# Two attention phases of a hybrid block: another order of the opening and of the row maxima

**Profile.** One profiled execution on the slowest core, in us unless ns is written; L12 is line 12 of the kernel. 1 busy time (PEld: TensorE's weight loads), 2 busy tenths in 40 slices (PEclk: granted clock), 3 DMA queues, 4 the chain that ended last, 5 costly groups with the idle time before them and its releaser, 6 DMA issues. The chain is left out here.

```text
span 3056.4 us, 49947 instructions
## 1 busy us (share of the span) xinstructions
PE 2784.0 (91%) x16000; PEld 1535.2 (50%) x16000; DVE 2319.8 (76%) x4431; ACT 2384.6 (78%) x4982; POOL 2267.3 (74%) x1681
## 2 busy tenths in 40 slices
PE   3477877769999999999999997999999999999988
PEld 2122222345555555555555554666666666666653
DVE  6599999959999999999999975555555555555549
ACT  4454445439999999999999984999999999999950
POOL 1399999829999999999999992666666666666630
PEclk7799999979999999999999997999999999999989
DMA  2466566425555555555555530000000000000000
GB/s 80 123 166 163 155 161 162 126 57 136 136 133 135 127 133 135 135 131 129 135 133 132 130 94 1 1 1 1 1 1 1 1 1 1 1 1 1 1 1 31
DMA packets 67256, 244.06 MB, mean 80 GB/s; under 512 B 12337, under 2 KB 23601, under 8 KB 66482
## 3 DMA queue, kind: packets, MB, share of 16 engines
q1 hardware_dynamic: 66994, 240.87, 31.2%
HBM read 234.93 MB, written 5.90 MB: 79 GB/s over the span
## 5 line engine op out<-in xcount | busy, mean ns | idle before, releaser
L1192 POOL TENSOR_TENSOR p_lo<-p,p_hi 128x768 f16<-128x768 f32 x864 | 1420.5, 1644 | 449.9 <-ACT p L1012 446.4
L1083 DVE TENSOR_REDUCE max_parts<-max_ps 128x1 f32<-128x384 f32 x1728 | 947.5, 552 | 536.4 <-PE max_ps L823 512.0
L1011 ACT ACTIVATE p_hi<-s_ps,escale 128x384 f16<-128x384 f32 x1728 | 1008.6, 584 | 145.5 <-PE s_ps L811 83.9
L1012 ACT ACTIVATE p<-s_ps,escale 128x384 f32<-128x384 f32 x1728 | 1003.0, 580 | 0.0
L823 PE MATMUL max_ps<-xT_hi,q_hi 128*128 128x384 f16 x1728 | 570.5, 331 | 33.5 <-DVE max_parts L1083 26.0
L809 PE MATMUL s_ps<-q_hi,xT_hi 128*128 128x384 f16 x1728 | 565.9, 327 | 7.6 <-ACT p L1012 4.2
L842 PE MATMUL pv_ps<-p_hi,tok_hi 128*128 128x384 f16 x1728 | 563.9, 326 | 3.2 <-POOL p_lo L1192 0.7
L810 PE MATMUL s_ps<-q_lo,xT_hi 128*128 128x384 f16 x1728 | 563.7, 326 | 0.0
L811 PE MATMUL s_ps<-q_hi,xT_lo 128*128 128x384 f16 x1728 | 563.7, 326 | 0.0
L844 PE MATMUL pv_ps<-p_hi,tok_lo 128*128 128x384 f16 x1728 | 563.3, 326 | 0.0
L843 PE MATMUL pv_ps<-p_lo,tok_hi 128*128 128x384 f16 x1728 | 563.3, 326 | 0.0
(11 more groups left out here) (206 smaller groups left out, 3057.4 us busy)
## 6 DMA issues: line engine op xcount, KB each, us to landing
rows<-rows_dram SPq DMA_DIRECT2D x384, 384.0 KB, 5.1
dx_rows<-rows_dram SPq DMA_DIRECT2D x256, 256.0 KB, 4.1
dx_rows<-rows_dram SPq DMA_DIRECT2D x64, 128.0 KB, 2.9
xin<-in_xin SPq DMA_DIRECT2D x1, 2304.0 KB
xres<-in_xin SPq DMA_DIRECT2D x2, 1152.0 KB, 6.9
out<-out_sb SPq DMA_DIRECT2D x8, 256.0 KB, 2.0
wqkvT<-in_wqkvT SPq DMA_DIRECT2D x1, 1536.0 KB, 6.3
rows_dram<-delta SPq DMA_DIRECT2D x2, 576.0 KB, 5.6
```

What stands on the lines that cost most here:

```text
L1011: nc.scalar.activation(p_hi[:, n % PR, j, :], src, ACT.Exp, scale=sc).then_inc(exp_hi, 1)
L1012: nc.scalar.activation(p32[:, n % PR, j, :], src, ACT.Exp, scale=sc).then_inc(exp_in, 1)
L1083: nc.vector.tensor_reduce(mxp[:, M % 2, i, c:c + 1], mps[:, n % 2, 0:W], AX.X, ALU.max).then_inc(mx_part, 1)
L1192: nc.gpsimd.tensor_tensor(p_lo[:, n % PR], p32[:, n % PR], p_hi[:, n % PR], ALU.subtract).then_inc(lo_in, 1)
```

**Old kernel.**

| what | value |
|---|---|
| median of 3 runs | 3053.03 us (3049.4 to 3057.26) |
| profiled execution | 3058.16 us, span 3056.4 us |
| TensorE busy | 2784.0 us, 91% of the span |
| VectorE busy | 2319.8 us, 76% |
| ScalarE busy | 2384.6 us, 78% |
| GpSimd busy | 2267.3 us, 74% |

**Task.**

```python
x = x + _L0_conv_ref(_gn(x), ...)              # group norm, 1x1 conv, two selective scans, 1x1 conv
t = _to_tokens(x)                              # (2, 2304, 128)
t = t + _L1_attn_ref(_ln_t(t), w_qkv, w_out, b_out)
t = t + _L1_ffn_ref(_ln_t(t), ...)             # top-2 of 8 experts

# _L0_conv_ref ends in
y = jnp.einsum('bldn,bln->bld', h, Cm) + Dp * xt      # Cm = xt @ WC ("C" below)
# _L1_attn_ref, 8 heads:
scores = jnp.einsum('bhid,bhjd->bhij', q, k) * d ** (-0.5)
A = jax.nn.softmax(scores, axis=-1)
z = jnp.einsum('bhij,bhjd->bhid', A, v)
return z.transpose(0, 2, 1, 3).reshape(B, N, h * d) @ w_out + b_out
```

**Change tried.** The opening, with and without the scan: the token sums go through four PSUM banks (`s_ps` and `max_ps`) and no longer wait for the bank two blocks back; only the maxima of turn 0 are found there; the transposes' evictions, the first queries and the f16 copies of the tokens stand at other places of the loop; of C only the first block is made. The maxima of turn 1 are found in turn 0, and those that follow in turns 1 to 3 at 24 a turn, so that from turn 4 on the maxima run two turns ahead as before (`RAMP`). The maximum of the next turn goes into its queries later in turns 0 to 2 (`ROW_AT`, `WHOLE_AT`). The blocks 1 to 5 of C are made at the end of turns 7, 15, 23, 31 and 39, in `misc_ps`. The phase without a scan has one small exponential ahead of `take_row(0)`.

```diff
-MLEAD = 2
-OPEN = [[(m, c) for m in range(MLEAD) for c in range(NC) if max(m, c) == j] for j in range(NC)]
+RAMP = {0: (3, 3, 3, 3, 2, 2, 2, 0, 0), 1: (3, 3, 3, 3, 3, 3, 2, 2, 2), 2: (3, 3, 3, 3, 3, 3, 2, 2, 2),
+        3: (3, 3, 3, 3, 3, 3, 2, 2, 2)}
+ROW_AT = {0: 8, 1: 8, 2: 6}
+WHOLE_AT = {0: 7, 1: 7, 2: 5, 3: 3}
...
+def maxima_of(T, kp):
+    per = RAMP.get(T, (2,) * KP)
+    first = NT + sum(sum(RAMP[x]) for x in range(min(T, len(RAMP)))) + NT * max(T - len(RAMP), 0) + sum(per[:kp])
+    return [divmod(n, NT) for n in range(first, min(first + per[kp], NF * NT))]
...
+    def ybank(k):
+        return (sps, mps)[k % 4 // 2][:, k % 2, 0:W]
...
 # TensorE, opening
-            for k in range(NQ + 4):
+            for k in range(2 * NQ):
                 if k < NQ:
                     token_sum(k)
                 if 2 <= k < NQ + 2:
                     turn_tokens(k - 2)
-                if k >= 4:
-                    if is_turn(k - 4) and k < LEAD + 4:
-                        project(k - 4 - LEAD)
-                    for M, c in OPEN[k - 4]:
-                        for i in range(TC):
-                            maxima(M, TC * c + i)
-                    if scan:
-                        rows_c(k - 4)
+                if 5 <= k < LEAD + 5:
+                    project(k - 5 - LEAD)
+                if k >= NQ:
+                    for i in range(TC):
+                        maxima(0, TC * (k - NQ) + i)
+                if scan and k == LEAD + 5:
+                    rows_c(0, pvps[:, 0])
...
 # TensorE, turns
-                    if kp == 4 and is_turn(T + 1):
+                    if kp == ROW_AT.get(T, 4) and is_turn(T + 1):
                         max_row(T)
...
+                    if scan and kp == KP - 1 and T % TU == TU - 1 and T + 1 < NF:
+                        pe.wait_ge(o_in, T)
+                        rows_c(T // TU + 1, misc)
+                    heads = maxima_of(T, kp)
                     for j in range(2):
                         if is_turn(T):
                             scores(T, 2 * kp + j)
-                        if is_turn(T + MLEAD):
-                            maxima(T + MLEAD, 2 * kp + j)
+                        for M, kt in heads[j:j + 1]:
+                            maxima(M, kt)
...
+                    for M, kt in heads[2:]:
+                        maxima(M, kt)
...
 # VectorE, turns
-                if is_turn(T + 1):
-                    whole_max(T + 1)
                 for kp in range(KP):
+                    if kp == WHOLE_AT.get(T, 0) and is_turn(T + 1):
+                        whole_max(T + 1)
```

More of the change, by code:

```diff
@@ L588, in _ @@
                     own_times_b(n + 6)
-def opening_place(turn, c):
-    return TC * [x for part in OPEN for x in part].index((turn, c))
+def maxima_of(T, kp):
+    per = RAMP.get(T, (2,) * KP)
+    first = NT + sum(sum(RAMP[x]) for x in range(min(T, len(RAMP)))) + NT * max(T - len(RAMP), 0) + sum(per[:kp])
+    return [divmod(n, NT) for n in range(first, min(first + per[kp], NF * NT))]
 def attention_phase(nc, m, s, b, scan, dram):
@@ L735, in project @@
                 F = T + LEAD
-                if T >= 2:
+                if T >= 3:
                     pe.wait_ge(o_in, T - 1)
@@ L743, in project @@
                     pe.wait_ge(xlo, F + 1)
+                if scan and T > 0 and T % TU == 0:
+                    pe.wait_ge(c_in, T // TU + 1)
                 w = slice((F // NC) * P, (F // NC + 1) * P)
@@ L770, in max_row @@
                 R = T + 1
-                if scan and T >= 1:
+                if T == 1:
+                    pe.wait_ge(o_in, 1)
+                elif scan and T >= 2:
                     pe.wait_ge(y_in, T)
@@ L785, in output @@
                 F = T - 1
-                if T + 1 < NF:
+                if T == 1 and scan:
+                    pe.wait_ge(y_in, 1)
+                elif T == 1:
+                    pe.wait_ge(ql_in, T + LEAD + 1)
+                elif T + 1 < NF:
                     pe.wait_ge(row_in, T + 2)
@@ L813, in maxima @@
             def maxima(M, kt):
-                n = place(M, kt)
+                n = M * NT + kt
                 c, i = divmod(kt, TC)
@@ L818, in maxima @@
                     pe.wait_ge(qh_in, M + 1)
-                if M < MLEAD:
+                if M == 0:
                     pe.wait_ge(xhi, c + 1)
@@ L822, in maxima @@
                     pe.wait_ge(mx_part, n - 1)
+                else:
+                    pe.wait_ge(t_in, 4)
                 nc.tensor.matmul(mps[:, n % 2, 0:W], q_hi[:, M % RING, i * P:(i + 1) * P],
@@ L834, in weighted_sum @@
                     if scan:
-                        pe.wait_ge(c_in, NC)
+                        pe.wait_ge(c_in, 1)
                 if kt == 0 and F < PV:
@@ L848, in token_sum @@
             def token_sum(k):
-                if k >= 2:
-                    pe.wait_ge(t_in, k - 1)
+                if k >= 4:
+                    pe.wait_ge(t_in, k - 3)
                 for r in range(TC):
-                    o = sps[:, k % 2, r * P:(r + 1) * P]
+                    o = ybank(k)[:, r * P:(r + 1) * P]
                     at = slice((TC * k + r) * P, (TC * k + r + 1) * P)
@@ L868, in turn_tokens, with rows_c @@
                 mm.then_inc(x_ps, 1)
[L870 to L874, removed]
+            def rows_c(c, bank):
+                nc.tensor.matmul(bank[:, 0:W], s["cw"][:, 1, :], xt1[:, c * W:(c + 1) * W],
                                  start=True, stop=True).then_inc(c_ps, 1)
-            for k in range(NQ + 4):
+            for k in range(2 * NQ):
                 if k < NQ:
@@ L955, in take_row, with take_c @@
                 nc.scalar.copy(q_hi[0:1, R % RING, :], misc[0:1, 0:W]).then_inc(row_in, 1)
+            def take_c(c, bank):
+                act.wait_ge(c_ps, c + 1)
+                nc.scalar.copy(csb[:, c * W:(c + 1) * W], bank[:, 0:W]).then_inc(c_in, 1)
             act.wait_ge(const_in, 1)
-            for k in range(NQ + 4):
+            for k in range(2 * NQ):
                 if k < NQ:
@@ L962, in _ @@
                                          bias=eps[:]).then_inc(std_in, 1)
-                if 2 <= k < NQ + 2:
-                    j = k - 2
+                if 3 <= k < NQ + 3:
+                    j = k - 3
                     act.wait_ge(x_ps, j + 1)
@@ L973, in _ @@
                     last.then_inc(xh_in, 1)
+                if 6 <= k < LEAD + 6:
+                    take_q(k - 6)
+                if k >= NQ:
+                    j = k - NQ
                     act.wait_ge(const_in, 2)
@@ L976, in _ @@
                     nc.scalar.copy(tok_hi[:, three(j), :], xh[:, three(j), :]).then_inc(hi_in, 1)
[L977 to L983, removed]
+                if scan and k == LEAD + 6:
+                    take_c(0, pvps[:, 0])
             if scan:
                 decay(0)
+            else:
+                act.wait_ge(rstd_in, NQ)
+                nc.scalar.activation(tstd[:, 0:1], eps[:], ACT.Exp)
+            take_row(0)
             for T in range(NF + 1):
@@ L997, in _ @@
                         nc.scalar.copy(z[:, F % 2, :], pvps[:, F % PV, 0:W]).then_inc(z_in, 1)
-                    if kp == 4 and is_turn(T + 1):
+                    if kp == ROW_AT.get(T, 4) and is_turn(T + 1):
                         take_row(T + 1)
+                    if scan and kp == KP - 1 and T % TU == TU - 1 and T + 1 < NF:
+                        take_c(T // TU + 1, misc)
                     if scan and kp == 5 and is_turn(T - 1) and T % TU == 0:
@@ L1086, in whole_max @@
             def whole_max(R):
-                v.wait_ge(mx_part, place(R, NT - 1) + 1)
+                v.wait_ge(mx_part, (R + 1) * NT)
                 nc.vector.tensor_reduce(mx_sb[:, R % 2, :], mxp[:, R % 2], AX.X, ALU.max).then_inc(mx_in, 1)
@@ L1106, in _ @@
                     nc.vector.tensor_tensor(tk[:, three(k), :],
-                                            sps[:, k % 2, 0:W].rearrange("p (r c) -> p r c", r=TC), row(0),
+                                            ybank(k).rearrange("p (r c) -> p r c", r=TC), row(0),
                                             ALU.add).then_inc(t_in, 1)
@@ L1132, in _ @@
                                             xT_hi[:, j * W:(j + 1) * W], ALU.subtract).then_inc(xlo, 1)
[L1133 to L1141, removed]
+                if 6 <= k < LEAD + 6:
+                    low_q(k - 6)
+                if k >= NQ:
+                    for i in range(TC):
+                        part_max(0, TC * (k - NQ) + i)
+            v.wait_ge(mneg_in, 1)
+            whole_max(0)
             for T in range(NF + 1):
-                M = T + MLEAD
-                if is_turn(T + 1):
-                    whole_max(T + 1)
                 for kp in range(KP):
+                    if kp == WHOLE_AT.get(T, 0) and is_turn(T + 1):
+                        whole_max(T + 1)
+                    heads = maxima_of(T, kp)
                     for j in range(2):
-                        if is_turn(M):
```

(6 more changed lines are left out.)

**After the run.** New time over old: 0.9973, so close to no change.

| | before | after |
|---|---|---|
| median, 8 runs each | 3053.55 us | 3045.19 us (3042.65 to 3050.37) |
| profiled execution's span | 3056.4 us | 3045.1 us |

The ratio after to before is 0.9973, 95% interval 0.9962 to 0.9984: the kernel is faster by 8.4 us, where 19 were forecast.

A forecast was written before the change was run, and what follows sets the result against it. Openings were taken as chains of small steps between engines, turns as bound by TensorE. 38 us saved in the openings less 19 returned in the turns gave about 19 us: 3034 us predicted, between 3019 and 3047.

The forecast's parts named there:

- the forecast of 38 us for the two openings: Both openings, first token sum to first scores: some 20 us saved in the first and 18 in the second.
- The second opening was priced at 18 us: Opening of the phase without the scan: no C but otherwise the same order as the first, so 18 us saved.
- Eighteen maxima fewer: First opening: halving its 36 maxima, about 0.6 us each on VectorE, gives about 10 us.
- Five blocks of C: First opening: taking out five of six blocks, about 1.3 us of TensorE each, gives about 6 us.
- Earlier token sums and shorter stalls: First opening: token sums that run ahead, and shorter stalls, give about 4 us.
- the price in the turns: Turns: moved work returns partly, about 14 us with the scan and about 5 us without, 19 in all.
- turn 0 was put at 2 us: Turn 0 with the scan: it waits for its late row, 2 us.
- turns 1 to 3 at 7.5: Turns 1 to 3 with the scan: bound by VectorE, they lose about 2.5 us each.
- five blocks of C at 5: Turns with the scan: five blocks of C made there cost about 1 us each.
- The reason given for turns 1 to 3: With the scan: six more maxima, 3.3 us a turn, exceed VectorE's 1.5 us of slack, so VectorE bounds these turns.
- 18 matmuls and two or three late rows: Turns without the scan, VectorE busy only 129 of 240 us: these cost about 5 us.
- The strongest way to the other side: Late maxima stall each first scan turn 6 us or more, openings give only 20: about 3064 us; slower had chance 0.10.

**Why the prediction was right in direction and more than twice too large.**

The kernel became faster by 8.4 us (0.9973 of before, 0.9962 to 0.9984); 19 were forecast, from 3053 to 3034 us. The time lay within the forecast range, near its upper end. The main cause of the gain is the two openings, each from the first token sum of an attention phase to its first scores: they lost 16.1 and 13.6 us in the profiles, 29.8 in all. The first turns (a turn is one head with 384 queries) and the five turns with a block of C (the factor of the scan's output) gave 19.7 us of it back, which leaves 10.1 us in that pair of profiles.

**What failed: the forecast of 38 us for the two openings.** 29.8 were measured.

- The second opening was priced at 18 us from the first one's 20, although it makes no C. The forecast's own terms, 10 us for the maxima and 4 for the sums, make 14; 13.6 were measured. This is the largest slip, 4.4 us, and needed no run to see. The kernel after's second opening took 44.2 to 46.2 us in the profiles of kernels that kept its order, so the slip may be up to 2 us larger.
- Eighteen maxima fewer were put at 10 us an opening, from 0.6 us each. With the maxima of turn 1 put back into the openings these grew by 8.0 and 9.6 us. TensorE's clock differed under the token sums of the first; counted from the last token sum, both openings grew by 9.3 us.
- Five blocks of C were put at 6 us, at 1.3 us a block. With all of C in the opening again it grew by 4.2 us. The 1.3 us had been read where TensorE's granted clock was 0.50; three of the blocks put back stood at clock 1.00 and took 0.64 us each. The turns then got 3.8 us shorter: the move is worth nothing that shows.
- Earlier token sums and shorter stalls were put at 4 us. What is left of the measured saving, when the parts above are taken off, is 2.6 us in the first opening (16.1 less 9.3 and 4.2) and 4.3 in the second (13.6 less 9.3); no run has this part alone, and the new places of the evictions, the first queries and the f16 copies are in it too. The reason was wrong for the banks: no sum had waited for one. Of the sums of the six blocks of tokens, 0 to 5, that of block 3 in the first opening began 10.4 us after the first both before and after, because it stands behind transposes that wait for normed tokens, and TensorE took both in the order of the program. With two banks again the openings took 47.4 and 44.9 us, with four 48.6 and 44.2; with the sums issued one round earlier they took 44.0 and 41.8, and the kernel 3035.05 us. What did come earlier is the last sum, block 5's, which had stood behind maxima: it began 18.0 us after the first in place of 24.5, and 15.7 in place of 22.2 in the second opening, and whatever moved it in a run of the same order moved the end of the opening by as much, within 0.2 us.

**What held in sum: the price in the turns.** About 14 us with the scan and 5 without were forecast, 13.8 and 5.9 measured. The parts erred both ways, so the close sum is in part luck: turn 0 was put at 2 us and cost 3.2, turns 1 to 3 at 7.5 and cost 7.1, five blocks of C at 5 and cost 3.5. The 2.5 us for each of turns 1 to 3 do not follow from the terms given for them either: 3.3 us of added maxima less 1.5 of slack make 1.8, and 2.0, 3.0 and 2.1 were measured.

**The reason given for turns 1 to 3 was right in part.** They were to become bound by VectorE with the scan. It was busy for 24.2 to 24.8 us of turns of 25.9 to 26.8, so it was near its limit but not full. 2.9 us of the 7.1 are TensorE's own, 18 matmuls more; the rest are single waits, most of them for a maximum on VectorE. With one maximum moved from step 3 to step 6 in each of these turns, turns 2 and 3 lost 0.35 and 0.55 us and turn 1 nothing, as TensorE then waited longer for the row of the next turn's maximum; turn 4 grew by 0.31.

Without the scan the forecast was 18 matmuls and two or three late rows, the matmuls that put the next turn's maximum into its queries. VectorE is busy there for 15 to 16 us of 24, and turns 2 and 3 grew by 2.4 us each, of which the added matmuls are 1.0. In turn 3 the rest was no late row: VectorE's small operation that negates the three row maxima was held up until a GpSimd operation ended, and TensorE waited 1.23 us for the maxima behind it. With that operation taken out turn 3 fell from 24.18 to 22.95 us. In turn 2 TensorE also waits 0.6 us between the row and the output, which stand in one step; that stayed, and was not tried.

The strongest way to the other side, 6 us and more lost in each first turn with the scan against 20 us gained in the openings, did not come: the longest loss was 3.2 us, and the openings gave 29.8.

The ramp as a whole, the maxima of turn 1 and the lead made up over turns 0 to 3, takes 17.6 us out of the openings and is worth 4.7 us, the difference of the medians when it alone was undone (3049.90 us). Without it the same small operation of VectorE was held up for 5.1 us in turn 1 of the scan, a turn 3.4 us longer than in the kernel before; so the ramp's worth without that accident may be nearer to 1 us; that was not measured.

**What to carry to other kernels.**

A term that is carried over from one phase to another has to be rebuilt from what that phase does: the second opening had none of the work that stood for 6 of the 20 us forecast for the first. Before buffers are added, look whether the producer ever waits for one: here no sum did. Its place in TensorE's program held it: the order was worth 4.6 and 2.4 us an opening (some 1.2 of the 4.6 through the clock), the banks nothing that shows. Work moved from a chain into full turns should be charged there first, with the waits that it starts and not its busy time alone. A price read in a stretch at half the clock does not hold where the clock is full: a block of C took 1.28 us at 0.50 and 0.64 at 1.00.

**What the runs showed of the hardware that was not expected.**

A VectorE operation on 128x3 elements, float32 to float16 by a constant, took 0.17 us while GpSimd was idle and up to 1.68 us in the kernel after, always until a GpSimd operation had ended; in the kernel with the ramp undone it took 5.09 us, through three GpSimd operations that followed the running one without a gap. The reduction that replaced it took 0.15 to 0.18 us in all 96 places, also in the midst of GpSimd's work. The Trainium skill, in SBUF — State Buffer, section Who interferes with whom, says that `tensor_scalar` can take a port pair that VectorE shares with GpSimd and is then blocked while GpSimd has it, and that `tensor_reduce` never contends on this chip. The trace agrees on both. The longest wait, 5.09 us, outlasted the operation that was running when it began, one of 1.65 us. Why it was passed over stays open: in turn 0 of the kernel after it ended with a GpSimd operation, at 686.70 and 686.68 us, although GpSimd's next had begun at 686.63.

TensorE's clock was not constant in the openings. Windows of the kernel after (start and end, length, busy us of PE, PEld, DVE, ACT and POOL with counts, granted clock, DMA share, GB/s):

```profile
632.00:640.00 8.00, 4.13 (x33) 3.36 (x32) 5.07 (x23) 5.50 (x16) 0.00 (x0) 1.00 0.33 105
640.00:648.00 8.00, 5.05 (x17) 2.39 (x17) 3.63 (x7) 4.06 (x11) 3.73 (x4) 0.50 0.11 46
```

After a stretch of full clock with TensorE busy for 4.1 of 8 us, the granted clock was 0.50, 1.2 GHz, for the rest of the opening, to 664.80 us, and matmuls of 384 columns that overlap to 0.163 us apiece in the turns stood 0.32 us apart there. In the kernel before, the last 44.5 us of the first opening were at both levels, 0.69 on the mean.
